# New orders, lags and PSUM banks for a state-space layer and a mixture of experts, pipelined over 32 sequences

### What does this kernel compute?

```python
# attention part: LayerNorm, then, for pairs (u, o) = xn @ W_in.T (256 hidden each)
u = silu(causal_depthwise_conv(u, conv_w, 4 taps) + conv_b)
g = u @ W_gate.T                       # 64 of rank, 16 of b, 16 of c
delta = softplus(g[..., :64] @ W_delta.T + delta_bias)
h_t = exp(-exp(A_log) * delta_t) * h_{t-1} + (delta_t * u_t) * b_t    # 256 x 16 states
y_t = sum_s(h_t * c_t) + D * u_t
x = x + (y * sigmoid(o) * o) @ W_out.T

# expert part, on xn2 = LayerNorm(x)
scores = softmax(xn2 @ gate_w.T)       # 8 experts, the best 2 weighted, times 2.5
y = sum_e(combine_e * (silu(xn2 @ w_gate_e) * (xn2 @ w_up_e)) @ w_down_e)    # width 176
x = x + y + (silu(xn2 @ sw_gate) * (xn2 @ sw_up)) @ sw_down                  # width 352
```

### What was edited?

Every instruction list is laid out anew; the shapes and the number of instructions of a middle step stay.

- TensorE: the sums of groups 5, 6 and 7 move to the next step, behind `gates(1)`; the convolution is done in two halves; the expert products, their weights and the down products are interleaved in another order.
- VectorE: the router's choice (`route`) comes earlier, the statistics of x are taken one step earlier (k+4), scans 5, 6 and 7 stand together; the cleared column of the decays follows the next scan or `take_y`.
- ScalarE: the logarithm of the variance comes ahead of decay 5, `rstd` after it; the router's exponentials move to the step before; the residual half of xn is copied earlier.
- delta: before, VectorE multiplied delta by u first, and ScalarE copied delta to `dd` after it (with a table load and a silu between softplus and copy). Now ScalarE copies right behind the softplus, and VectorE multiplies when the copy is done.
- The sync queue spreads delta before it handles the rows of b and c, and the latter are spread in the same step.
- The banks of gates, ups, comb and the other short-lived PSUM tiles are assigned anew. The first sequence's front stages come ahead of the loop.

```diff
 PAIRS = CHUNKS // 2
 COMBS = 1 + (RCHUNKS - 1) // 2
 PARTS = 2
+STAGED, LOADED = 2, 5
+FIRST, LAST_STEP = -3, SEQS + 2
 PRODUCTS = ((0, 0), (1, 0), (0, 1))
 EPS = 1e-5
 SCALE = 2.5
@@ -46,14 +48,10 @@
 OWN = (0, 4)
 OTHERS = GROUPS - len(OWN)
-FIRST = 3
-GATE_BANK = [0, 2, 1, 0, 0, 0, 0]
-UP_BANK = [1, 0, 2, 1, 1, 2, 1]
-EARLY = 4
-COMB_BANK = [0, 1, 0, 1, 0, 1]
+GATE_BANK = [0, 2, 2, 2, 0, 0, 2]
+UP_BANK = [1, 0, 1, 0, 1, 0, 0]
+COMB_BANK = [1, 1, 2, 1, 1, 2]
 def rows(chunk):
@@ -184,21 +182,21 @@
         y_ps = acc_ps[:, 0:T]
         down_ps = acc_ps[:, T:2 * T]
-        proj_ps = banks[0][:, 0:TILES * DIM]
-        delta_ps = banks[1][:].rearrange("p (c t) -> p c t", c=HALVES)
-        combT_ps = banks[1][0:LOW + EXPERTS, 0:T]
-        gate_ps = banks[2]
-        xnT_ps = banks[2][:, 0:T]
+        proj_ps = banks[1][:, 0:TILES * DIM]
+        delta_ps = banks[0][:].rearrange("p (c t) -> p c t", c=HALVES)
+        combT_ps = banks[2][0:LOW + EXPERTS, 0:T]
+        gate_ps = banks[1]
+        xnT_ps = banks[0][:, 0:T]
         conv_ps = banks[2]
         g_ps = banks[2][0:GATES, 0:T]
-        z_ps = banks[2][:].rearrange("p (c t) -> p c t", c=HALVES)
+        z_ps = banks[0][:].rearrange("p (c t) -> p c t", c=HALVES)
         xn2T_ps = banks[2][:, 0:T]
-        logit_ps = banks[2][:, 0:16].rearrange("p (j e) -> p j e", j=TILES)
-        marked_ps = banks[1][:, 0:TILES * (FILL + EXPERTS)].rearrange("p (j e) -> p j e", j=TILES)
-        inv_ps = banks[1][:, 36:38]
-        comb_ps = banks[1][:, 48:64].rearrange("p (j e) -> p j e", j=TILES)
+        logit_ps = banks[0][:, 0:16].rearrange("p (j e) -> p j e", j=TILES)
+        marked_ps = banks[2][:, 0:TILES * (FILL + EXPERTS)].rearrange("p (j e) -> p j e", j=TILES)
+        inv_ps = banks[2][:, 36:38]
+        comb_ps = banks[2][:, 48:64].rearrange("p (j e) -> p j e", j=TILES)
...
@@ sync: order of a step; helpers cut @@
+            def body(k, on, later):
                 if on(-3):
+                    store(k - 3)
+                if k + 4 < SEQS and k + 4 >= LOADED:
+                    load_x(k + 4)
+                if later(1):
+                    spread_delta(k + 1)
+                if later(2):
+                    rows_out(k + 2)
+                if later(2):
+                    spread_bc(k + 2)
...
@@ gpsimd: order of a step @@
+            def body(k, on, later):
                 if k == -1:
+                    inject_group(0, 0)
+                    inject_group(0, 1)
+                    inject_group(0, 2)
+                if later(0):
+                    inject_group(k, 1)
+                    inject_group(k, 2)
+                if on(0):
+                    inject_group(k, 3)
+                    read_group(k, 1)
+                    inject_group(k, 4)
+                    read_group(k, 2)
+                    read_group(k, 3)
+                    inject_group(k, 5)
+                    inject_group(k, 6)
+                    inject_group(k, 7)
+                if later(3) or on(-1):
+                    shifts(k - 1)
+                if later(1):
                     inject_group(k + 1, 0)
+                if on(0):
+                    read_group(k, 5)
+                    read_group(k, 6)
+                    read_group(k, 7)
...
@@ scalar: the parts of the delta and of the norms @@
+            def log_vars(m):
+                act.wait_ge(ln_shift, m + 4)
+                if m + 4 < SEQS:
+                    act.wait_ge(ln1_var, TILES * (m + 5))
+                if m >= 0:
+                    act.wait_ge(ln2_var, TILES * (m + 1))
+                act.activation(log_var[:], mean_var[:, :, 1], ACT.Ln, bias=eps[:, 0:1]).then_inc(ln_small, 1)
+                act.activation(neg_mean[:], mean_var[:, :, 0], ACT.Copy, scale=-1.0).then_inc(ln_small, 1)
+            def rstds(m):
+                act.wait_ge(ln_small, 2 * (m + 5))
+                act.activation(rstd[:], log_var[:], ACT.Exp, scale=-0.5).then_inc(ln_rstd, 1)
+            def softplus(n):
+                act.wait_ge(z_copied, n)
+                act.activation(delta_ps, z_sb[:], ACT.Softplus).then_inc(delta_done, 1)
+            def copy_delta(n):
+                act.wait_ge(delta_done, n + 1)
+                for half in range(HALVES):
+                    act.wait_ge(rep_in[half], 16 * JB * n)
+                act.copy(dd[:, :, 0, :], delta_ps).then_inc(dd_done, 1)
...
+            def body(k, on, later):
+                if on(-2) or on(1):
                     act.preload_act_table_set("silu_and_others")
                 if on(-2):
+                    silu(k - 2, 0)
+                    silu(k - 2, 1)
+                if later(2):
+                    norm1(k + 2)
+                if on(-2):
+                    silu(k - 2, 2)
                 if on(1):
+                    gate_silu(k + 1)
+                if later(2):
+                    xn_high(k + 2)
+                if on(-2):
+                    silu(k - 2, 3)
+                if on(0):
                     act.preload_act_table_set("natural_log_exp_and_others")
                     decays(k, 2)
+                if later(2):
+                    xn_low(k + 2)
+                if on(-2):
+                    copy_combT(k - 2)
                 if on(0):
                     decays(k, 3)
+                    decays(k, 4)
+                if later(1):
+                    act.preload_act_table_set("softplus")
+                if on(-2):
+                    act.wait_ge(h_done, PAIRS * (k - 2) + 4)
+                if on(2) and not on(-2):
+                    act.wait_ge(xnT_low, k + 3)
+                if later(1):
+                    softplus(k + 1)
+                    copy_delta(k + 1)
                 if k == -1:
                     act.wait_ge(weights_ready, WEIGHTS)
+                    act.preload_act_table_set("natural_log_exp_and_others")
                     decays(0, 0)
                     decays(0, 1)
                     act.preload_act_table_set("silu_and_others")
+                if later(2) or on(-2):
+                    act.preload_act_table_set("silu_and_others")
+                if later(2):
+                    conv_silu(k + 2)
+                if on(-2):
+                    silu(k - 2, 4)
+                if later(2):
+                    copy_g(k + 2)
+                if on(-2):
+                    silu(k - 2, 5)
+                    silu(k - 2, 6)
+                if later(3) or on(-1) or on(0) or later(1):
                     act.preload_act_table_set("natural_log_exp_and_others")
+                if later(3) or on(-1):
+                    log_vars(k - 1)
                 if on(0):
                     decays(k, 5)
+                if later(3) or on(-1):
+                    rstds(k - 1)
                 if on(0):
                     decays(k, 6)
                 if on(-1):
+                    norm2(k - 1)
                 if on(0):
                     decays(k, 7)
                 if on(-1):
+                    xn2_high(k - 1)
+                if later(2):
+                    copy_z(k + 2)
+                if on(-1):
+                    xn2_low(k - 1)
+                if later(1):
                     decays(k + 1, 0)
+                if on(-1):
+                    router_exps(k - 1)
+                if later(1):
                     decays(k + 1, 1)
...
@@ vector @@
+            def clear_first(n, q):
+                dve.wait_ge(read_own_done, own(n, q) + 1)
+                dve.memset(decay_ps[:, q % 2, :, 0:1], 0.0).then_inc(decay_zero, 1)
+            def stats_x(n):
+                dve.wait_ge(x_loaded[n % RX], 16 * (n // RX + 1))
+                dve.wait_ge(ln1_var, TILES * n)
+                for j in range(TILES):
+                    last = dve.bn_stats(stats1[:, j, :], x_in[n % RX][:, j, :])
+                last.then_inc(stats1_done, 1)
+            def moments_x(n):
+                dve.wait_ge(stats1_done, n + 1)
+                dve.wait_ge(ln_small, 2 * n)
+                for j in range(TILES):
+                    dve.bn_aggr(mean_var[:, j, :], stats1[:, j, :]).then_inc(ln1_var, 1)
+            def moments_x1(n):
+                dve.wait_ge(stats2_done, n + 1)
+                dve.wait_ge(ln_small, 2 * (n + 4))
+                for j in range(TILES):
+                    dve.bn_aggr(mean_var[:, TILES + j, :], stats2[:, j, :]).then_inc(ln2_var, 1)
+            def times_u(n):
+                dve.wait_ge(dd_done, n + 1)
+                for half in range(HALVES):
+                    dve.wait_ge(rep_in[half], 16 * JB * n)
+                dve.tensor_tensor(dd[:, :, 1, :], delta_ps, u[n % RU][:], ALU.mult).then_inc(du_done, 1)
...
+            def body(k, on, later):
                 if k == -1:
                     dve.wait_ge(consts, 4)
                     dve.tensor_copy(csel[:], csel_rows).then_inc(csel_ready, 1)
                     dve.wait_ge(ffn_loaded, 16 * len(ffn_loads))
                     dve.wait_ge(padded, 2)
```

(270 more changed lines are left out.)

995 lines of the change are left out of this document (346 added, 649 removed).

### What does the profiler show before the change?

One profiled execution on the slowest core, in us unless ns is written; L12 is line 12 of the kernel. 1 busy time (PEld: TensorE's weight loads), 2 busy tenths in 40 slices (PEclk: granted clock), 3 DMA queues, 4 the chain that ended last, 5 costly groups with the idle time before them and its releaser, 6 DMA issues. The chain is left out here.

```text
span 1213.8 us, 25690 instructions
## 1 busy us (share of the span) xinstructions
PE 1121.7 (92%) x9075; PEld 918.1 (76%) x9075; DVE 1069.3 (88%) x1702; ACT 1003.7 (83%) x2115; POOL 1068.8 (88%) x502
## 2 busy tenths in 40 slices
PE   5667999999999999999999999999999999998887
PEld 4445887787878778788887877778777778876676
DVE  5568999999998999999999999999999999998854
ACT  5878888988887898888889888888888888887642
POOL 3899999999998999999999999999999999998820
PEclk8768999999999999999999999999999999998899
DMA  7433444343334434324443433344343334433000
GB/s 195 121 96 81 111 110 110 85 115 85 83 104 108 106 89 115 87 79 107 112 111 80 115 93 78 103 111 111 80 115 102 80 92 110 107 94 91 5 6 9
DMA packets 71481, 115.05 MB, mean 95 GB/s; under 512 B 8173, under 2 KB 30394, under 8 KB 71354
## 3 DMA queue, kind: packets, MB, share of 16 engines
q1 hardware_dynamic: 71354, 113.42, 37.0%
HBM read 41.04 MB, written 5.24 MB: 38 GB/s over the span
## 5 line engine op out<-in xcount | busy, mean ns | idle before, releaser
L423 POOL TENSOR_TENSOR inject<-rep,bc 128x1024 f32<-128x1024 f32 x256 | 605.7, 2392 | 26.3 <-DMA rep<-dd 26.3
L433 POOL TENSOR_TENSOR read<-state,bc 128x1024 f32<-128x1024 f32 x192 | 453.4, 2384 | 11.7 <-DVE state L702 10.2
L702 DVE TENSOR_TENSOR_SCAN state<-decay_ps,inject 128x1024 f32<-128x1024 f32 x192 | 431.6, 2276 | 20.1 <-ACT decay_ps L526 19.3
L526 ACT ACTIVATE decay_ps<-rep,neg_a 128x255 f32<-128x255 f32 x1024 | 425.4, 461 | 8.2 <-DVE state L702 3.4
L1004 PE MATMUL acc_ps<-ffn_down,features 128*128 128x128 f32 (+1 forms) x1792 | 244.8, 281 | 0.5 <-DVE features L731 0.5
L1004 PEld LDWEIGHTS acc_ps<-ffn_down,features 128*128 128x128 f32 (+1 forms) x1792 | 220.3, 192 | 23.2 <-issue 6.6
L970 PE MATMUL work_ps<-xn2T_part,ffn_gate 128*128 128x256 f32 x1344 | 218.4, 299 | 5.8 <-ACT g_silu L513 3.0
L513 ACT ACTIVATE g_silu<-work_ps 128x512 f32<-128x512 f32 x224 | 134.6, 601 | 104.5 <-PE work_ps L970 93.3
L970 PEld LDWEIGHTS work_ps<-xn2T_part,ffn_gate 128*128 128x128 f32 x1344 | 179.4, 192 | 51.3 <-ACT g_silu L513 21.8
L979 PE MATMUL work_ps<-xn2T_part,ffn_up 128*128 128x256 f32 x1344 | 192.5, 283 | 0.0
L723 DVE TENSOR_TENSOR features<-g_silu,work_ps 128x512 f32<-128x512 f32 x224 | 150.0, 681 | 46.0 <-PE work_ps L979 45.4
(11 more groups left out here) (134 smaller groups left out, 1244.5 us busy)
## 6 DMA issues: line engine op xcount, KB each, us to landing
rep<-dd SPq DMA_DIRECT2D x256, 256.0 KB, 4.7
bc<-bc_rows SPq DMA_DIRECT2D x64, 512.0 KB, 4.8
x_in<-in_L_attn_x_dram SPq DMA_DIRECT2D x32, 128.0 KB, 2.1
out_dram<-result SPq DMA_DIRECT2D x32, 128.0 KB, 1.8
bc_rows<-g_sb SPq DMA_DIRECT2D x32, 32.0 KB
state<-in_L_ffn_w_gate_dram SPq DMA_DIRECT2D x1, 704.0 KB, 4.5
inject<-in_L_ffn_w_up_dram SPq DMA_DIRECT2D x1, 704.0 KB, 6.0
ffn_down<-in_L_ffn_w_down_dram SPq DMA_DIRECT2D x1, 704.0 KB, 7.2
```

The costliest lines, as they stand in the source:

```text
L423: pool.tensor_tensor(inject[:, at % RI], du_all, b_all, ALU.mult).then_inc(inject_done, 1)
L433: pool.tensor_tensor(read[:, at % RR], state[:, at % RS], c_all, ALU.mult).then_inc(read_done, 1)
L526: last = act.activation(decay_ps[:, at % 2, j, 1:T], rep[(HALVES * n + half) % RP][:, j, 0, 1:T], ACT.Exp, scale=neg_a[:, col:col + 1])
L702: dve.tensor_tensor_scan(to, decays, inject[:, at % RI].rearrange("p j t -> p (j t)"), 0.0, ALU.mult, ALU.add).then_inc(state_done, 1)
```

### What were the times without the change?

| | |
|---|---|
| median of 3 runs | 1220.03 us (1216.91 to 1220.68) |
| span of the profiled execution | 1213.8 us |
| PE (matmul) busy | 1121.7 us, 92% |
| DVE (VectorE) busy | 1069.3 us, 88% |
| ACT (ScalarE) busy | 1003.7 us, 83% |
| POOL (GpSimd) busy | 1068.8 us, 88% |
| DMA | 115.05 MB, mean 95 GB/s |

### What was predicted before the run?

With four engines nearly full and no work removed, the prediction took GpSimd's waits, 2.1 us a step, as the most to win. Only the delta part counted: 31 x 0.8 = 24 us, so 1220 - 24 = 1196 us, range 1155 to 1240 us.

### Did it help?

The kernel now needs 3.1% less time.

The new kernel takes 1181.28 us (median of 4 runs, 1180.67 to 1182.42) against 1218.47 us for the kernel before, timed beside it. The ratio is 0.969 (95% interval 0.967 to 0.972): 37 us less.

A forecast was written before the change was run, and what follows sets the result against it.

The forecast's parts named there:

- Four engines are near their limit; only idle time can go; 65 us at most.: Middle of the run: GpSimd, VectorE, ScalarE and TensorE nearly full; removing GpSimd's idle time wins at most about 65 us.
- GpSimd's waits for rstd and for the spread delta, 2.1 us a step, are what there is to win, so an earlier delta gives 0.8 us a step.: GpSimd's row: waits of 1.3 us for rstd and 0.8 us for the spread delta each step; the latter should go.
- The copy order is worth 24 us.: After the softplus: copying delta first finishes copy and product about 1.1 us earlier, saving 31 x 0.8 = 24 us.
- The wait for rstd stays for the larger part; read 5 will wait for VectorE.: GpSimd's 1.3 us rstd wait mostly stays, as rstd remains behind decay 5; three scans together make read 5 wait for VectorE.
- Start and end unchanged.: Before and after the loop's steps: start and end of the kernel were counted as unchanged.
- The other side: One new cross-wait, at scan 6 or 7 or TensorE's step head: 0.7 us a step, about 1242 us; slower 0.28.

### Why the prediction got the side and the size roughly, and the mechanism wrong

The kernel went from 1218.5 to 1181.3 us; the forecast was 1196 us in a range of 1155 to 1240.

**The main cause.** A step of the loop shrank from 35.28 to 34.02 us on average. What set a calm step before (35.0 us; a calm step is one in which the spread delta is not late) was a ring of dependent work: ScalarE from the silu of expert pair 3 through the recurrence's decays 2 to 4 to the softplus; then TensorE's expert products and ScalarE's next silus, up to VectorE's scan 5; then VectorE to the next step's pair 1, whose bank the expert product of pair 3 needs; and so back to that silu. The change took 1.0 us out of ScalarE's part (9.98 to 8.98 us): the silu of the state-space gate now runs while ScalarE would wait for TensorE ahead of silu 3 (the wait was 1.6 us and is 0.3 us), and the router's exponentials run a step earlier. It took 1.0 us out of VectorE's part (scan 5 to scan 0, 9.38 to 8.38 us): two weighings moved ahead of scan 5, into time in which VectorE would idle for TensorE and for decay 5. About 0.5 us came back behind the softplus and 0.2 us twice elsewhere, so the calm step won 1.0 us. Another 0.2 us of the mean are long steps that are gone: before, the spread delta was sometimes late, and GpSimd passed that on to TensorE's expert products.

In the new kernel, putting the gate's silu back cost 0.74 us a step (about 25 us in all by the two ratios), the exponentials 0.75 us (about 24 us), the weighings 0.66 us (about 23 us). These costs add up to more than the gain: the new step has other rows tied with the ring, and an undone move also makes others wait. So each of the three is needed, but their shares of the 37 us are not settled. The new banks and TensorE's new order as a whole were never tried alone.

**"Four engines are near their limit; only idle time can go; 65 us at most."** This held. GpSimd's busy time is 1068.8 us before and 1068.3 us after, and the step of 34.0 us stands 1 us above its 33 us of work.

**"GpSimd's waits for rstd and for the spread delta, 2.1 us a step, are what there is to win, so an earlier delta gives 0.8 us a step."** This step failed. It counted GpSimd's wait as the price and put at nothing what the earlier copy delays on ScalarE. With the copy put first in the old kernel and nothing else changed, the wait for the delta did vanish, and the kernel took 1231.4 us, 12 us more: the copy stood in front of a silu in the ring, the calm step grew by 0.65 us, and GpSimd waited 1.9 instead of 1.3 us for rstd. With rstd made ahead of decay 5 alone, that wait vanished, the one for the delta grew to 2.0 us, and the kernel took 1232.4 us. With both it took 1244.1 us. So most of GpSimd's idle time was a result of the step and not its cause. The part that did lengthen steps was small: only where GpSimd waited more than about 0.65 us for the spread delta did TensorE's next expert products start late. With one step of lowered clock among them, these steps made the old kernel's mean step 0.27 us longer than its calm one, about 8 us over 31 steps, where the prediction counted 0.8 us a step. That the forecast and the result lie on the same side is in good part luck: the edit that it rests on makes the old kernel slower, and the gain came from moves that it doesn't name.

The Trainium skill, page "Perfetto Trace Analysis", section "Identifying the Most-Contended Engine", says to judge VectorE, ScalarE and GpSimd by occupancy and to work on the most contended engine first. Of these three GpSimd was the busiest (636 of 680 us; VectorE 634, ScalarE 591), and yet both edits that released it made the kernel slower, by 12 and 13 us. With engines so nearly even, the order of busy time alone did not say what to move.

**"The copy order is worth 24 us."** In the new layout alone it has a value of that kind: with the product first again the kernel took 1198.9 us, 17 us more than with the copy first. The path is another than forecast: TensorE's expert product of pair 4 now uses the bank of delta and waited up to 1.2 us for the copy.

**"The wait for rstd stays for the larger part; read 5 will wait for VectorE."** The first half was wrong (1.3 to 0.5 us a step). GpSimd's idle time is the step less its 33 us of work, so a shorter step leaves less to wait; which of the moves took it from this wait no run separates. The second was right in its sense: waits of reads for scans rose from 0.2 to 0.5 us a step.

**"Start and end unchanged."** Near, not exact: the start lost 4.9 us, the end gained 1.5 us.

**The other side**, decay 5 standing behind norm work or TensorE waiting for the last weighing, was to add 0.7 us a step; its time, 1242 us, lay just outside the stated range. In the new kernel the logarithm does stand ahead of decay 5, and that is part of what was given back; it didn't come near the 2 us that the ring lost. The same kind of cost did appear in the old kernel: with the norm's logarithm and rstd ahead of decay 5 the calm step grew by 0.5 us. The size, 37 us against 24 us, was short because the prediction counted one wait of GpSimd and not what left ScalarE's and VectorE's rows.

TensorE's sums of groups 5 and 6, put back into their own step in the new kernel, changed nothing (1181.7 us). The longest step of the old kernel in 300 to 980 us took 37.1 us, where calm ones took 35.0 us: there GpSimd waited 1.1 us for the spread delta, and TensorE's granted clock then fell to 0.50 (1.2 GHz) for 3.4 us. The new kernel has no such step there. Why the time of the spread varies stays open.

### What carries over to other kernels?

When several engines are nearly full and tied by semaphores, follow one mark (a silu, a scan) from step to step through every engine that releases it, and sum the stretches: what shortens the loop is work moved off that ring into a wait on it. The idle time of the fullest engine tells how much can be won at most, not where. Compare long steps with calm ones too: a wait that is harmless in a calm step can be what makes the long ones. A move can leave the ring at one place and come back at another, as the exponentials did in the old kernel (3 us where 12 to 16 us were expected), so look at what stands behind the new place too; a PSUM bank shared by two products is one of the links, and changing it can be what makes a move pay.

### What did the runs show of the hardware?

A switch of ScalarE's tables costs 1.3 us in the row here: the softplus of the kernel before ends at 611.55 us (610.95 + 0.60), the load starts at 611.57 and takes 1.28 us, and the next silu starts at 612.87.

```profile
611.57 1.28 ACT L594 ACT_TABLE_LOAD   x1
612.87 0.60 ACT L513 ACTIVATE g_silu<-work_ps 128x512 f32<-128x512 f32 x1
```

The Trainium skill, page "ScalarE: Activation LUTs", section "What ACT_TABLE_LOAD costs", gives 1283 ns for the load, with which the trace agrees, and about another 1380 ns for a drain, of which this row shows nothing: the measured switch, 1.3 us, is what counts here.

The new start has no load of its own ahead of the first norm. ScalarE's timeline from the start of the kernel after:

```profile
3.99 1.28 ACT L546 ACT_TABLE_LOAD   x1 [3.99 <-DVE mean_var L803]
5.28 0.30 ACT L546 ACTIVATE log_var<-mean_var,eps 128x4 f32<-128x4 f32 x1
5.49 0.19 ACT L547 ACTIVATE neg_mean<-mean_var 128x4 f32<-128x4 f32 x1
5.69 1.28 ACT L551 ACT_TABLE_LOAD   x1
6.99 0.20 ACT L551 ACTIVATE rstd<-log_var 128x4 f32<-128x4 f32 x1
```

Two loads stand there, one for the logarithm and one for the exponential, and the first begins only when the variance is there. In the kernel before, one load at 0.81 us, named in the program, served both, and rstd was begun at 4.39 us instead of 6.99. This is 2.6 us of the 4.9 us that the start lost, by the traces alone; no run took it out.
